# 192 channels contracted as 128 + 64 rows in paired row tiles, and the image products of chunk 1 moved between two halves of the scores

### What does this kernel compute?

```python
def fused(x, x_txt):
    tok = patches @ W.T + b                      # 196 patches of 768 values -> 192 channels
    h = concatenate([class_token, tok]) + pos_emb
    h = concatenate([h, text_encoder(x_txt)])    # 274 x 192
    n = layernorm(h)
    q, k = elu(n @ Wq) + 1, elu(n @ Wk) + 1      # 4 heads of 64
    v, gate = n @ Wv, sigmoid(n @ Wg)
    num = causal(q @ k.T) @ v                    # linear attention
    h = h + (num / den) @ Wo * gate
    return h + switch_moe(layernorm(h))          # 16 experts, capacity 64 rows of each sample
```

### What does the change do?

The first 128 channels are contracted in one product of 128 rows and the last 64 in one of 64 rows. The weights of the last 64 stand twice, on partitions 0 to 63 and 64 to 127, and so does the transposed input, so that two 64-row products into different banks use different row halves of the array. Queries and keys are made in the order 128-row product of both banks, then 64-row product of both; values and gate make all six 128-row products first, then three pairs of 64-row ones. ScalarE copies the 64-row transposes of the normalised input twice, and VectorE the 128-row ones. The image products of chunk 1 (part 2) move from the head of a turn to a place between the first and the second four scores. VectorE's sum of image products and position with its statistics moves behind the masks of the second four scores.

```diff
-        xT = S.sb("xT", [128, 2, KD, PADT])
+        xT = S.sb("xT", [128, 2, 2, PADT])
...
-                    act.activation(nT[0:96, 0, 0:SEQ], B[1][0:96, 0:SEQ], ACT.Copy)
-                    act.activation(nT[0:96, 1, 0:SEQ], B[2][0:96, 0:SEQ], ACT.Copy).then_inc(nT_ready, 1)
+                    act.activation(nT[:, 0, 0:SEQ], B[1][:, 0:SEQ], ACT.Copy)
+                    act.activation(nT[0:D1, 1, 0:SEQ], B[2][0:D1, 0:SEQ], ACT.Copy).then_inc(nT_ready, 1)
...
-                    act.activation(xT[0:96, p2, 0, 0:SEQ], B[1][0:96, 0:SEQ], ACT.Copy).then_inc(xT_lo, 1)
+                    act.activation(xT[0:D1, p2, 1, 0:SEQ], B[2][0:D1, 0:SEQ], ACT.Copy)
+                    act.activation(xT[D1:128, p2, 1, 0:SEQ], B[2][0:D1, 0:SEQ], ACT.Copy).then_inc(xT_hi, 1)
...
             def turned(source):
 
-                for k in range(KD):
-                    for n in range(NC_):
-                        mm = pe.transpose(B[1 + k][0:96, C_OFF[n]:C_OFF[n] + C_LEN[n]],
-                                          source[0:C_LEN[n], n, 96 * k:96 * k + 96], ident[0:C_LEN[n], 0:C_LEN[n]])
+                for n in range(NC_):
+                    rows, to = slice(0, C_LEN[n]), slice(C_OFF[n], C_OFF[n] + C_LEN[n])
+                    pe.transpose(B[1][:, to], source[rows, n, 0:D0], ident[rows, rows])
+                    mm = pe.transpose(B[2][0:D1, to], source[rows, n, D0:D], ident[rows, rows])
                 return mm
 
-            def attend(m, p2, projected):
+            def attend(m, p2, projected, between):
 
                 pe.wait_ge(fm, 4 * m + 8)
                 for g in range(2):
+                    if g == 1:
+                        between()
                     for part in range(2):
                         for r in range(2):
                             n = 4 * g + 2 * part + r
@@ -887,23 +890,39 @@
                     pe.wait_ge(h2_ready, m - 1)
                 elif attended:
                     pe.wait_ge(vg_ready, 4 * m)
-                for n, (w, c) in enumerate(((wq, 0), (wq, 1), (wk, 0), (wk, 1))):
-                    for k in range(KD):
-                        mm = pe.matmul(B[3 + n][:, 0:SEQ], w[:, k, 128 * c:128 * c + 128], xT[:, p2, k, 0:SEQ],
-                                       start=(k == 0), stop=(k == KD - 1))
-                    mm.then_inc(qk_done, 1)
+                for w, first in ((wq, 0), (wk, 2)):
+                    for c in range(2):
+                        pe.matmul(B[3 + first + c][:, 0:SEQ], w[:, 0, 128 * c:128 * c + 128], xT[:, p2, 0, 0:SEQ],
+                                  start=True, stop=False, skip_group_check=True)
+                    for c in range(2):
+                        rows = slice(D1 * c, D1 * c + D1)
+                        pe.matmul(B[3 + first + c][:, 0:SEQ], w[rows, 1, 128 * c:128 * c + 128], xT[rows, p2, 1, 0:SEQ],
+                                  start=False, stop=True, skip_group_check=True).then_inc(qk_done, 1)
 
             def values_gate(m, p2, attended):
-                for n, (w, width, chunks) in enumerate(((wv, DIM, (0, 1)), (wv, DIM, (2,)), (wg, D, (0, 1)), (wg, D, (2,)))):
-                    if attended:
-                        pe.wait_ge(masked, 8 * (m - 1) + n + 5)
-                    else:
-                        pe.wait_ge(qk_read, 4 * m + n + 1)
-                    for c, cc in enumerate(chunks):
-                        for k in range(KD):
-                            mm = pe.matmul(B[3 + n][0:CH, c * width:(c + 1) * width], xT[:, p2, k, C_OFF[cc]:C_OFF[cc] + CH], w[:, k, :],
-                                           start=(k == 0), stop=(k == KD - 1))
-                    mm.then_inc(vg_done, 1)
+
+                parts = [(0, 0, wv, DIM, 0), (0, DIM, wv, DIM, 1), (1, 0, wv, DIM, 2), (2, 0, wg, D, 0), (2, D, wg, D, 1), (3, 0, wg, D, 2)]
+
+                def part(j, level, rows, start):
+                    bank, col, w, width, cc = parts[j]
+                    return pe.matmul(B[3 + bank][0:CH, col:col + width], xT[rows, p2, level, C_OFF[cc]:C_OFF[cc] + CH], w[rows, level, :],
+                                     start=start, stop=(level == 1), skip_group_check=True)
+
+                for j in range(6):
+                    bank, col = parts[j][0:2]
+                    if col == 0:
+                        if attended:
+                            pe.wait_ge(masked, 8 * (m - 1) + bank + 5)
+                        else:
+                            pe.wait_ge(qk_read, 4 * m + bank + 1)
+                    part(j, 0, slice(0, 128), col == 0)
+                low, high = slice(0, D1), slice(D1, 128)
+                part(0, 1, low, False)
+                part(3, 1, high, False)
+                part(1, 1, low, False).then_inc(vg_done, 1)
+                part(4, 1, high, False)
+                part(2, 1, low, False).then_inc(vg_done, 1)
+                part(5, 1, high, False).then_inc(vg_done, 2)
...
-                if a:
+                if a and not b2:
                     tokens(i, p2, 2)
                 if b1:
                     queries_keys(i - 1, q2, attended=b2, finished=c)
                 if b2:
                     if c and not b1:
                         pe.wait_ge(h2_ready, i - 2)
-                    attend(i - 2, p2, projected=b1)
+                    attend(i - 2, p2, projected=b1, between=lambda: tokens(i, p2, 2) if a else None)
                 if c:
...
                     ch.step(mm)
                     ch.settle()
                     dve.tensor_scalar(ve2[:], mv2[:, :, 1], LN_EPS, None, ALU.add).then_inc(var2, 1)
-                if a:
-
-                    if not isinstance(i, int) or i > 3:
-                        dve.wait_ge(base_ready, i - 3)
-                    dve.wait_ge(tok_done, i + 3)
-                    dve.tensor_tensor(h[:, p4, 0:2, :], B[0][0:CH, 0:2 * D].rearrange("p (c n) -> p c n", c=2), posb[:],
-                                      ALU.add).then_inc(h_ready, 1)
-                    dve.wait_ge(h_ready, i + 2)
-                    dve.wait_ge(text_ready, i + 1)
-                    for n in range(NC_):
-                        mm = dve.bn_stats(out=st1[:, n, :], in_=h[:, p4, n, :])
-                    ch.step(mm)
-                    ch.settle()
-                    carry(dve, passed_dve)
-                    for n in range(NC_):
-                        mm = dve.bn_aggr(out=mv1[:, n, :], in_=st1[:, n, :])
-                    ch.step(mm)
-                    ch.settle()
-                    dve.tensor_scalar(ve1[:], mv1[:, :, 1], LN_EPS, None, ALU.add).then_inc(var1, 1)
                 if c:
                     dve.wait_ge(rstd2, i - 2)
                     if not isinstance(i, int) or i > 3:
...
                     mm.then_inc(normed, 1)
                 if b2:
                     masks(4)
+                if a:
+
+                    if not isinstance(i, int) or i > 3:
+                        dve.wait_ge(base_ready, i - 3)
+                    dve.wait_ge(tok_done, i + 3)
+                    dve.tensor_tensor(h[:, p4, 0:2, :], B[0][0:CH, 0:2 * D].rearrange("p (c n) -> p c n", c=2), posb[:],
+                                      ALU.add).then_inc(h_ready, 1)
+                    dve.wait_ge(h_ready, i + 2)
+                    dve.wait_ge(text_ready, i + 1)
+                    for n in range(NC_):
+                        mm = dve.bn_stats(out=st1[:, n, :], in_=h[:, p4, n, :])
+                    ch.step(mm)
+                    ch.settle()
+                    carry(dve, passed_dve)
+                    for n in range(NC_):
+                        mm = dve.bn_aggr(out=mv1[:, n, :], in_=st1[:, n, :])
+                    ch.step(mm)
+                    ch.settle()
+                    dve.tensor_scalar(ve1[:], mv1[:, :, 1], LN_EPS, None, ALU.add).then_inc(var1, 1)
                 if d:
 
                     wide = [CH, NC_, EXP]
...
-                    dve.tensor_copy(xT[0:96, p2, 1, 0:SEQ], B[2][0:96, 0:SEQ]).then_inc(xT_hi, 1)
+                    dve.tensor_copy(xT[:, p2, 0, 0:SEQ], B[1][:, 0:SEQ]).then_inc(xT_lo, 1)
...
-        r[n] = np.zeros((128, KD, a[w].shape[1]), f)
-        r[n][0:96] = a[w].reshape(KD, 96, -1).transpose(1, 0, 2)
+        r[n] = np.zeros((128, 2, a[w].shape[1]), f)
+        r[n][:, 0], r[n][0:D1, 1] = a[w][0:D0], a[w][D0:D]
+        if n != "w_router":
+            r[n][D1:128, 1] = a[w][D0:D]
```

More of the change, by code:

```diff
@@ L590, in fusion_phase @@
         bias = S.sb("bias", [CH, 2, D])
[L591 to L594, removed]
+        wq = S.sb("wq", [128, 2, DIM])
+        wk = S.sb("wk", [128, 2, DIM])
+        wv = S.sb("wv", [128, 2, DIM])
+        wg = S.sb("wg", [128, 2, D])
         wo = S.sb("wo", [128, DIM // 128, D])
-        wr = S.sb("wr", [128, KD, EXP])
+        wr = S.sb("wr", [128, 2, EXP])
         lnw = S.sb("lnw", [CH, D])
@@ L627, in fusion_phase @@
         rt = S.sb("rt", [CH, 2, NC_, ROW])
-        nT = S.sb("nT", [128, KD, PADT])
+        nT = S.sb("nT", [128, 2, PADT])
         best = S.sb("best", [CH, NC_])
```

### What did one profiled run look like?

How to read it: one execution, slowest core, us unless ns; L and a number is a source line. 1 busy time by engine, 2 the same in 40 slices (tenths; PEclk the granted TensorE clock), 3 DMA queues, 4 the chain that set the end, 5 groups by cost and what they waited for, 6 DMA issues and landing times. The chain is left out here.

```text
span 3329.7 us, 86388 instructions
## 1 busy us (share of the span) xinstructions
PE 2941.5 (88%) x30110; PEld 2584.1 (78%) x30111; DVE 1890.6 (57%) x5792; ACT 901.9 (27%) x2326; POOL 1393.6 (42%) x1948
## 2 busy tenths in 40 slices
PE   2788888886999999999999999999996499999998
PEld 1577567743888888888888888888886499999998
DVE  2578678763566666666666666666675333333332
ACT  0455455542222222222222222222221011111111
POOL 6333223411244444444444444444455244444443
PEclk9999999985999999999999999999997799999999
DMA  1000000001011111111111111111111655655563
GB/s 41 13 0 0 1 1 0 0 1 54 31 46 53 42 49 53 45 45 45 45 45 45 45 45 45 45 45 45 45 54 32 227 193 190 194 191 198 192 190 115
DMA packets 122537, 229.07 MB, mean 69 GB/s; under 512 B 44943, under 2 KB 84139, under 8 KB 122120
## 3 DMA queue, kind: packets, MB, share of 16 engines
q1 hardware_dynamic: 73992, 92.42, 9.3%
q10 hardware_dynamic: 22032, 90.25, 8.5%
q0 software_dynamic: 26352, 44.60, 4.0%
HBM read 175.86 MB, written 56.06 MB: 70 GB/s over the span
## 5 line engine op out<-in xcount | busy, mean ns | idle before, releaser
L772 POOL TENSOR_SCALAR f_ob<-f_rt 99x192 f32<-99x192 f32 x192 | 145.6, 767 | 491.2 <-DVE f_rt L1149 491.1
L1369 PE MATMUL m_y<-m_wo,m_hidT 128*128 x1836 | 324.0, 326 | 0.7 <-DVE m_ob L1446 0.7
L847 PE MATMUL f_bank<-f_w_tok,f_patches 128*99 128x192 f32 x1536 | 290.0, 333 | 19.8 <-DMA f_patches<-in_patches 19.8
L1270 POOL DMA_INDIRECT out<-m_ob,m_ids x153 | 158.5, 1036 | 342.2 <-DVE m_ob L1446 334.6
L1369 PEld LDWEIGHTS m_y<-m_wo,m_hidT 128*128 128x128 f32 x1836 | 294.8, 190 | 1.1 <-issue 1.0
L763 POOL DMA_INDIRECT expert_table<-f_tid_i,f_slot x192 | 193.1, 1006 | 177.2 <-DVE f_slot L1107 117.4
L847 PEld LDWEIGHTS f_bank<-f_w_tok,f_patches 128*99 128x99 f32 x1536 | 239.8, 168 | 20.8 <-issue 20.0
L918 PEld LDWEIGHTS f_bank<-f_va,f_at 128*77 128x77 f32 (+2 forms) x3072 | 252.4, 159 | 0.1
L918 PE MATMUL f_bank<-f_va,f_at 128*77 128x65 f32 (+2 forms) x3072 | 251.2, 242 | 0.0
L1434 DVE TENSOR_SCALAR m_hidT<-m_u 128x384 f32<-128x384 f32 x153 | 85.3, 557 | 275.8 <-PE m_u L1358 274.0
L1352 PE MATMUL m_u<-m_xa,m_wi 128*128 128x128 f32 x1836 | 231.1, 276 | 1.6 <-ACT m_xa L1308 1.6
(11 more groups left out here) (221 smaller groups left out, 6726.0 us busy)
## 6 DMA issues: line engine op xcount, KB each, us to landing
m_wi<-in_wi ACTq DMA_DIRECT2D x153, 576.0 KB
f_patches<-in_patches SPq DMA_DIRECT2D x64, 594.0 KB, 4.6
token_rows<-f_rt SPq DMA_DIRECT2D x64, 150.0 KB
token_rows<-f_rt SPq DMA_DIRECT2D x64, 148.5 KB
m_wo<-in_wo SPq DMA_DIRECT2D x1, 9216.0 KB, 25.7
token_rows<-f_rt SPq DMA_DIRECT2D x64, 116.7 KB
out<-f_ob SPq DMA_DIRECT2D x64, 74.2 KB
out<-f_ob SPq DMA_DIRECT2D x64, 73.5 KB
```

Source lines behind the costliest of these rows:

```text
L772: mm = pool.tensor_scalar(ob[:, q, n, :], rt[:, q, n, 0:D], rt[:, q, n, 2 * D:2 * D + 1], None, ALU.mult)
L847: mm = pe.matmul(B[0][0:CH, n * D:(n + 1) * D], xk[:, p2, k, n * CH:(n + 1) * CH], wt[:, k, :], start=(k == 0), stop=(k == KP - 1))
L1270: pool.indirect_dma_start(out=out.rearrange("b t n -> (b t) n"), out_offset=bass.IndirectOffsetOnAxis(ap=idt[:, p:p + 1], axis=0), in_=ob[ ...
L1369: mm = pe.matmul(ps_y[:, 0:D], hidT[:, par, f, :], wo[:, ds(e, 1), f, :].rearrange("p e n -> p (e n)"), start=(f == 0), stop=(f == FC - 1))
```

### What were the times without the change?

| | |
|---|---|
| Time, median of 3 runs | 3335.89 us (3331.95 to 3341.38) |
| Profiled execution | 3331.54 us, span 3329.7 us, mean granted clock of TensorE 0.948 |
| Busy over the span | PE 2941.5 us (88%), PEld 2584.1 (78%), DVE 1890.6 (57%), ACT 901.9 (27%), POOL 1393.6 (42%) |
| Fusion stage, 770 to 2480 us | PE busy 1578.88 of 1710 us, granted clock 0.94 |
| 1603 to 1606, 1606 to 1609, 1609 to 1612 us | PE busy 2.44, 2.71 and 3.00 of 3 us; granted clock 1.00, 0.76, 0.67 |
| Records of L904, busy | values (256 columns) 217.4 us x768, gate (192 columns) 135.3 us x768 |
| ScalarE's two reads of a query or key bank | L808 mean 399 ns, L809 mean 394 ns |

### What was predicted before the run?

It placed the effect in the fusion stage, 1710 us with TensorE busy 1579 us. Per image -1.8, -1.9, +1.4, +0.6 and +0.5 gave -1.2 us, times 64 about 75, taken as 65: 3270 us, range 3190 to 3345.

### Did it help?

Run time went up by 0.9%.

The changed kernel takes 3360.5 us (median; 3358.14 to 3373.34) where the kernel before took 3333.69 us beside it: a ratio of 1.009, with a 95% interval from 1.0075 to 1.0104. It is slower, by about 27 us.

The account below looks back on a forecast made before the run.

Parts of the forecast that it names:

- New wait at the head of a turn: Fusion stage: queries and keys wait for the attention result's add, which the image products had covered; some +1.4 us an image.
- Clock unchanged: TensorE's clock, 0.94 over the fusion stage, dips after idle time; no change counted, since idle time remains.
- Wait for the masks: Second half's scores wait 27.0 us in 14 images; moved image products of 2.2 us fill it, -1.9 us an image.
- Products: Paired 64-row records at 0.62 of full ones: queries and keys 0.8 us, values and gate 1.0 us; -1.8 us an image.
- Late values and key banks: Values finishing late, about +0.5 us an image; key banks finishing together delay first scores behind ScalarE, +0.6 us.
- The way to the slower side that was named: New wait in every image, late scores behind it, clock falling after it, +0.6 us an image: 3375 us; slower 0.15.

### Why was the prediction wrong?

A gain of 64 us was forecast and the kernel became 27 us slower. The main cause: the move took 2.0 us of image products from a place where they hid VectorE's sum of the attention result, and TensorE now stands for 1.5 us there, at the head of every turn, 93.5 us in all (the head wait), and makes queries and keys at the lower clock behind it in 28 of 59 turns. With that wait cut to 0.6 us, by waiting for VectorE's two bank reads and not for the sum behind them, the changed kernel took 3220.82 us, and with the wait filled by extra products that nothing reads it took 3319.29 us. By their ratios to the kernel before on one chip (0.9675 and 0.9971, against 1.009) that is about 138 and 40 us less; of the 138 us some 40 go with a stand of VectorE that became shorter in the same run (an estimate, under the clock).

A turn was forecast 1.2 us shorter and came out 0.42 us longer. By its parts: the waits for the masks (VectorE masks the first four scores before the second four may be written) fell by 1.3 us, and the new wait took 1.46 us; the paired products won 0.99 us on their own records, and the banks of keys and values that end late took back 0.92 us; the clock took 0.24 us. A rest of 0.1 us lies in other records and was not followed. So three steps of the forecast failed: the saving in the products (1.8 us, 0.8 us too large), the wait for the masks (1.9 us, 0.6 us too large) and the clock (put at nothing, 0.24 us). Point by point:

- **New wait at the head of a turn, forecast +1.4 us: right** (93.5/64 = 1.46 us).
- **Clock unchanged "since idle time remains": wrong.** The clock's cost (half of TensorE's busy time at the lower clock) rose by 0.24 us a turn, from 1.09 to 1.33, and it was not a fixed tax: it hung on where TensorE stood idle. In the kernel before, part of the time at the lower clock lay in the waits themselves (0.26 of 2.44 us a turn), where it costs nothing. After, nearly all of it (2.65 of 2.66 us) lay on products. When the head wait was cut by 0.9 us, no turn of 59 made queries and keys at the lower clock, the time at the lower clock fell to 0.12 us a turn, and a mean granted clock of 0.95 became 1.00. Not all of that is the head wait's. In the changed kernel 11 of the 39 stretches at the lower clock (61 of 157 us) came behind a wait of some 2 us for the masks, in the turns where VectorE's loop of four turns starts again and VectorE stands for 2.07 + 2.50 us. In the run with the shorter head wait the second of these stands was gone, and the waits for the masks fell by 10 us. These 10 us and half of the 61 us are the 40 us of the estimate; why the stand went away is open. With the wait filled, both stands of VectorE were there (2.24 and 2.29 us in one of those turns), and the clock's cost still fell to 0.45 us.
- **Wait for the masks, forecast -1.9 us: over-sized.** The 1.9 us were a mean of unlike turns. In the trace of before (VectorE, then TensorE, start and length; in brackets the idle time ahead):

```profile
1542.68 0.88 DVE L1032 BATCH_NORM_STATS2 f_st<-f_h 99x6 f32<-99x192 f32 x3 [2.10 <-issue]
1546.03 0.31 DVE L1037 BATCH_NORM_AGGREGATE f_mv<-f_st 99x2 f32<-99x6 f32 x3 [2.47 <-issue]
...
1551.49 1.58 PE L875 MATMUL f_bank<-f_qk 64*99 64x274 f32 x4 [5.12 <-DVE f_at L1026]
...
1605.06 1.05 PE L875 MATMUL f_bank<-f_qk 64*99 64x274 f32 x4 [0.56 <-DVE f_at L1026]
```

  In every fourth turn, where the program's loop of four turns starts again, VectorE stands for 2.10 + 2.47 us without a releaser, and the masks come 5.1 us late. In the others the wait is 0.56 us, or 0.9 us right behind the late turn. Products of 2.0 us can fill only 0.56 us of a wait of 0.56 us, and in the late turn they leave some (2.0 us in most of those turns after the change). Over the stage the waits for masks and for the normalised rows behind them fell from 93.3 + 14.3 to 22.0 + 1.7 us: 1.3 us a turn.
- **Products, forecast -1.8 us: right in kind, over-sized; on their own records they won 0.99 us, and all of TensorE's work fell by 0.53 us.** Queries and keys at full clock, first before, then after the change with the first scores behind them (PE, start, length):

```profile
1541.05 2.01 PE L892 MATMUL f_bank<-f_xT,f_wq 128*128 128x274 f32 x8
1542.90 2.01 PE L892 MATMUL f_bank<-f_xT,f_wk 128*128 128x274 f32 x8
...
1663.51 1.19 PE L895 MATMUL f_bank<-f_xT,f_wq 128*128 128x274 f32 x4 [1.46 <-DVE f_h L1177]
1664.63 0.73 PE L899 MATMUL f_bank<-f_xT,f_wq 64*128 64x274 f32 x4
1665.29 1.19 PE L895 MATMUL f_bank<-f_xT,f_wk 128*128 128x274 f32 x4
1666.41 0.73 PE L899 MATMUL f_bank<-f_xT,f_wk 64*128 64x274 f32 x4
1666.98 0.63 PE L878 MATMUL f_bank<-f_qk 64*99 64x274 f32 x4
1667.92 0.54 PE L881 MATMUL f_bank<-f_qk 64*99 64x175 f32 x2 [0.31 <-ACT f_r L809]
1668.30 0.31 PE L882 MATMUL f_bank<-f_qk 64*99 64x77 f32 x2
1668.50 0.54 PE L881 MATMUL f_bank<-f_qk 64*99 64x175 f32 x2
1668.88 0.31 PE L882 MATMUL f_bank<-f_qk 64*99 64x77 f32 x2
1669.12 2.19 PE L848 MATMUL f_bank<-f_w_tok,f_patches 128*99 128x192 f32 x12
```

  Four 64-row records take 0.66 us from start to start of what follows, and the four 128-row ones ahead of them 1.12 us, where before eight full records took 1.85 us, 0.92 us for four. The forecast took a 64-row record at 0.62 of a full one and put the 128-row ones at no change: the first came out at 0.72, and each group of four of the second 0.20 us longer. The Trainium skill's page "TensorEngine Tiling (Array Packing)" says under "Key Properties" that a change of the tiling mode drains TensorE; the 0.20 us that the 128-row records take more agree with it. No run isolates that switch, so its part in the 0.20 us is not shown. Queries and keys fell by 0.34 us a turn at full clock (3.79 to 3.45), and values and gate by 0.65 us (4.56 to 3.91, the wait behind them left out), not by 0.8 and 1.0 us.

  The scores gave some back: the two row halves of the second pair used to overlap, as the records of before show,

```profile
1545.38 0.46 PE L878 MATMUL f_bank<-f_qk 64*99 64x175 f32 x2
1545.68 0.23 PE L879 MATMUL f_bank<-f_qk 64*99 64x77 f32 x1
1545.68 0.39 PE L878 MATMUL f_bank<-f_qk 64*99 64x175 f32 x1
1545.74 0.25 PE L879 MATMUL f_bank<-f_qk 64*99 64x77 f32 x1
```

  and now ScalarE, which reads two key banks that end together, frees them some 0.6 us apart, and they run one after the other (1667.92 and 1668.50). From their start to the image products behind them the first four scores take 2.14 us, 0.31 us of that as idle time; in the kernel with the move alone, where no products are paired, it is 1.47 us.
- **Late values and key banks, forecast +0.5 and +0.6 us of waits:** both came. The values cost half of it, 0.26 us a turn (16.4 us in all). The key banks cost what was forecast, but only 0.30 us as a wait (19.3 us in all); the other 0.36 us are the overlap that the scores lost.
- **The two halves of the change were taken as a sum, and they are not one.** With the row tiles alone (the paired products, and everything else in its old place) the kernel took 3311.99 us against 3327.59 us of before on the same chip (0.9957), with the move alone (two contractions of 96 rows) 3344.58 us (1.0051), with both 1.009. By a turn's parts the work adds up (-0.46 and -0.04 us, with both -0.53). Idle time is 0.20 us and the clock's cost 0.39 us above the sum of the two, which is more than the 0.42 us by which a turn became longer. With the row tiles alone the waits for the masks fell by 15 us as the waits for ScalarE came; after the move little of them is left to fall. Why the clock costs more with both was not isolated.

The range of 3190 to 3345 us ended 15 us below the result. The way to the slower side that was named, a clock that falls behind the new wait in every turn for 0.6 us, came in part: the clock fell there in 28 of 59 turns, and its whole cost rose by 0.24 us a turn. The rest of the way to 3360.5 us came from the two savings that were put too large. That the 3375 us named for this way lie near the result is partly luck. The forecast's "some 26 us" of busy time an image should read 1579/64 = 24.7 us; its sum does not use it.

### What carries over to other kernels?

Before work is moved into a wait, look at what it hides where it stands now: the same trace showed an engine that was never idle there only because of these products. A mean wait over pipelined turns should be split by turn first, since a filler recovers no more than its own length in a long wait and no more than the wait in a short one. On TensorE an idle gap may cost again in the clock behind it: here a wait filled with 1.3 us of useless work a turn made the kernel some 40 us faster, since the clock's cost fell by 0.88 us a turn. The better repair was a finer semaphore, at the last read of a bank and not at the end of the sum. When a small edit gains more than it should, look for what else moved: in that run a stand of VectorE had gone as well.

### What was not expected of the hardware?

- The clock's cost did not go with the sum of the gaps. The kernel before had less idle time a turn than the row tiles alone (1.81 and 2.13 us) and a higher cost of the clock (1.09 and 0.88 us); the changed kernel with the head wait cut to 0.6 us and the one with that wait filled had nearly the same idle time (1.41 and 1.45 us) and 0.06 and 0.45 us of the clock's cost. In the filled one all 12 stretches at the lower clock began inside one of 12 stands of TensorE of 2.6 to 4.4 us, or within 0.4 us of its end. The Trainium skill's page "TensorE: Matmul & The Clock Gate" says in its Part 1 that half rate is the default and that activity releases it; the filled gap agrees: a mean granted clock of 0.98 over 59 turns, where the changed kernel had 0.95.

```profile
920.00:2496.00 1576.00, 1490.55 (x11496) 0.98 0.17 48
```

- VectorE's stand of 4.6 us at the restart of its loop of four turns (2.10 + 2.47 us without a releaser) ended in 5.1 us of wait on TensorE in the kernel before. It is there in every fourth turn before and after the change, with either half of the change alone and with the wait filled; with queries and keys released by the two bank reads only its first part is left (2.2 to 2.5 us). Its cause is open.
